# Attention with six places instead of four for the exponentials, and the output projection's weights loaded in two pieces

## The chip, the cores and the metric

The kernel runs as one program on all 8 cores of a Trainium2 chip; each core works on one of the 8 sequences of the batch, and no core waits for another. The time is the device time in microseconds of the slowest core. Engines: TensorE (PE, its weight load PEld), VectorE (DVE), ScalarE (ACT), GpSimd (POOL) and SyncE (SP), which only issues DMAs here.

## What is computed

Two pre-norm layers on `x` of 8 x 2048 x 1024. Layer 0 is a state-space mixer and a mixture of 8 experts; layer 1, which the change touches, is attention with a distance bias and a low-rank feed-forward:

```python
x = x + _L0_attn_ref(_layernorm(x), ...)
x = x + _L0_ffn_ref(_layernorm(x), ...)
x = x + _L1_attn_ref(_layernorm(x), Wqkv, bqkv, Wout, bout)
x = x + _L1_ffn_ref(_layernorm(x), U1, V1, b1, U2, V2, b2)

def _L1_attn_ref(x, Wqkv, bqkv, Wout, bout):       # 16 heads of 64
    qkv = (x @ Wqkv + bqkv).reshape(B, L, 3, n_heads, head_dim)
    q, k, v = (qkv[:, :, 0], qkv[:, :, 1], qkv[:, :, 2])
    scores = jnp.einsum('bqhd,bkhd->bhqk', q, k) / math.sqrt(head_dim)
    bias = -jnp.abs(pos[None, :] - pos[:, None])
    scores = scores + slopes[None, :, None, None] * bias[None, None]
    probs = jax.nn.softmax(scores, axis=-1)
    out = jnp.einsum('bhqk,bkhd->bqhd', probs, v).reshape(B, L, D)
    return out @ Wout + bout
```

## The kernel before

Each core holds its 2048 tokens in 16 tiles of 128. SBUF is one arena with places given by hand; DY is the start of the region that layer 1 uses, 102 KB a partition.

**Ahead of the attention** (1546 to 1645 us of the trace) the experts' outputs are combined: for each of 16 tiles SP loads yA, yB and xres (lines 1472 to 1479), VectorE adds them up and counts c_res (lines 1416 and 1421), then takes the statistics of the layer norm; ScalarE normalises, TensorE transposes into lnT, and between the tiles TensorE already does projections of head pairs 0 and 1 (pe_first_qkv, line 1621), which ScalarE evacuates (act_first_qkv). Their weights wq are loaded by POOL (line 1812) after c_res has reached 4. The order on ScalarE for a tile is: normalise the tile before, evacuate projections, evacuate the transposes, square root (line 1395), which VectorE waits for.

**The attention** handles 16 heads in 8 pairs. A unit is a head pair p and a chunk of 512 queries, u = 4p + qc, 32 in all; a step is a unit and a tile of 128 keys. Tiles of keys whose bias makes them vanish are left out, so pairs 0, 1 and 2 have 34, 44 and 58 steps and the others 64: 456 in all. Step i:

- TensorE: two score matmuls, one for each head of the pair (pe_score_step, line 1683), into pR for even i and pG for odd i. They wait for the exponential of step i-2, which read the same tile.
- ScalarE: one exponential over both heads (act_exp_step, line 1729), from pR or pG into place i % 4 of eS. It waits for the scores and, as the place was used by step i-4, for value step i-4 (pv_mm).
- VectorE: the product with the exponentiated bias from the Toeplitz tile, in place (line 1746).
- TensorE: two value matmuls (pe_value_step, lines 1700 and 1705), accumulating in pY over the unit.

TensorE's order is written out in pe_attention: for even i the scores of i and i+1, value step i-3, value step i-2, then filling: pieces of two matmuls each, projections of the next head pair (line 1577) and transposes of its values (line 1573), spread over the steps by qkv_fill; pair 7 has no filling. Where step i-3 is the last of a unit, the filling stands between the two value steps: this is called a turn here. There ScalarE copies half of pY to stA (line 1722) and VectorE the other half to stB (line 1765), and the next unit's first value step waits for both. The denominators go through DRAM and back (sp_attention), VectorE takes their reciprocal at the steps of R_STEP (line 1735), and POOL multiplies stA and stB into OT (lines 1830 and 1832).

POOL also loads wq of pair p+2 at the start of pair p, and at unit 28, when all projections are done, the output projection's weights wo (line 1827) into the place of wq. After the attention TensorE multiplies OT by wo (pe_wo, line 1857), and POOL loads the feed-forward's weights.

The places that the change touches: OT DY to 32 KB, qk 32 to 48, vt 48 to 60, eS 60 to 68, wq and wo 68 to 84, stA from 84. In the feed-forward V1 is at 32 KB, U2 at 48, V2 at 64.

Of the kernel before, what the change touches and what calls it, by code (L numbers as in the profile page):

```python
# [10 lines left out]
BF16 = mybir.dt.bfloat16  # L11
# [13 lines left out]
KB = 1024  # L25
# [201 lines left out]
U_FIRST = {}  # L227
# [71 lines left out]


FFN_AUX, AUXI = ffn_aux()

R_STEP = {min(U_LAST[u] + 14, U_LAST[u + 1] + 4): u for u in range(31)}
assert len(R_STEP) == 31 and sorted(R_STEP, key=R_STEP.get) == sorted(R_STEP)
# [2 lines left out]
def build_program():  # L307
# [6 lines left out]
    W = {}  # L314
# [10 lines left out]
    with contextlib.ExitStack() as stack:  # L325
        P = Prog(nc)
# [1194 lines left out]
        OT = P.sb_at("OT", [128, 8, T], BF16, DY)  # L1521
        qk = P.sb_at("qk", [128, 2, 2, T], BF16, DY + 32 * KB)
        vt = P.sb_at("vt", [128, 2, 16, 192], BF16, DY + 48 * KB)
        eS = P.sb_at("eS", [128, 4, 1024], BF16, DY + 60 * KB)
        wq = P.sb_at("wq", [128, 2, 8, 384], BF16, DY + 68 * KB)
        wo = P.sb_at("wo", [128, 8, 1024], BF16, DY + 68 * KB)
        stA = P.sb_at("stA", [128, 2, 512], F32, DY + 84 * KB)
        stB = P.sb_at("stB", [128, 2, 512], F32, DY + 88 * KB)
        invb = P.sb_at("invb", [128, 2, 512], F32, DY + 92 * KB)
# [159 lines left out]
        def pe_value_step(pe, j):  # L1689
            p, qc, kt, lo, hi = STEPS[j]  # L1690
            u = 4 * p + qc
            first, last = j == U_FIRST[u], j == U_LAST[u]
            if j == 0:
                pe.wait_ge(v_set, 1)
            if p == 0 and kt >= 8:
                pe.wait_ge(q_ev, qkv_index(0, "t", 1) + 1)
            pe.wait_ge(sc_al, j + 1)
            if first and u >= 1:
                pe.wait_ge(u_ev, u)
            pe.matmul(pY[:, 512 + lo:512 + hi], vt[:, p % 2, kt, 64:192],  # L1700
                      eS[:, j % 4, 512 + lo:512 + hi], start=first, stop=last,
                      skip_group_check=True)
            if first and u >= 1:
                pe.wait_ge(u_ea, u)
            pe.matmul(pY[0:65, lo:hi], vt[:, p % 2, kt, 0:65], eS[:, j % 4, lo:hi],  # L1705
                      start=first, stop=last, skip_group_check=True).then_inc(pv_mm, 1)

        def act_attention(act):
# [14 lines left out]

        def act_exp_step(act, i):
            act.wait_ge(sc_mm, i + 1)
            if i >= 4:
                act.wait_ge(pv_mm, i - 3)
            p, qc, kt, lo, hi = STEPS[i]
            act.activation(eS[:, i % 4, :].rearrange("p (h c) -> p h c", h=2)[:, :, lo:hi],  # L1729
                           pS2[i % 2][:, :].rearrange("p (h c) -> p h c", h=2)[:, :, lo:hi],  # L1730
                           AF.Exp).then_inc(sc_ex, 1)

# [4 lines left out]
        def dve_attention(dve):  # L1737
            for i in range(NSTEP + 4):
                if i < NSTEP:
                    p, qc, kt, lo, hi = STEPS[i]  # L1740
                    if i == U_FIRST[4 * p]:
                        dve.wait_ge(t_ld[p % 2], 16 * (p // 2 + 1))
                    dve.wait_ge(sc_ex, i + 1)
                    off = qc * 512 - kt * 128 + 1920
                    es = eS[:, i % 4, :].rearrange("p (h c) -> p h c", h=2)[:, :, lo:hi]
                    dve.tensor_tensor(es, es, toep[:, p % 2, :, off + lo:off + hi],  # L1746
                                      ALU.mult).then_inc(sc_al, 1)
                    if i % 2 == 1 or i == NSTEP - 1:
                        for pp, kind, b, k in QKV_FILL[i - 1] * (i % 2) + QKV_FILL[i]:
                            if k == 3:  # L1750
                                dve_qkv_evac(dve, pp, kind, b)
                if i in R_STEP:
                    dve_inverse(dve, R_STEP[i])
                if i % 2 == 1:
                    for j in (i - 2, i - 1):
                        if j in U_LAST.values():
                            dve_unit_end(dve, j)
            dve_inverse(dve, 31)
# [48 lines left out]
            sp.dma_start(out=b2_b[:], in_=W["b2"].broadcast_to([128, 1024])).then_inc(b2_ld, 16)  # L1807

        def pool_attention(pool):
            pool.wait_ge(c_res, 4)  # L1810
            for p in range(2):
                pool.dma_start(out=wq[:, p], in_=W["Wqkv"][p]).then_inc(wq_ld[p], 16)
            pool.wait_ge(l_nm[2], NT)
# [5 lines left out]
            for u in range(32):  # L1819
                p = u // 4  # L1820
# [3 lines left out]
                                   ).then_inc(wq_ld[p % 2], 16)  # L1824
                if u == 28:
                    pool.wait_ge(q_mm, len(QKV_ORDER))
                    pool.dma_start(out=wo[:], in_=W["Wout"]).then_inc(wo_ld, 16)
                pool.wait_ge(ib_ld[u % 2], 32 * (u // 2 + 1))
                sl = slice((u % 4) * 512, (u % 4 + 1) * 512)
                pool.tensor_tensor(OT[0:64, p, sl], stA[0:64, u % 2, :],  # L1830
# [13 lines left out]


        def pe_wo(pe):
            pe.wait_ge(wo_ld, 16)
            pe.wait_ge(u_ea, 32)
            pe.wait_ge(u_ev, 32)
            for tt in range(NT):  # L1850
# [4 lines left out]
                for nh in range(2):  # L1855
                    for a in range(8):
                        ins = pe.matmul(acc[tt % 3][:, nh * 512:(nh + 1) * 512],
                                        OT[:, a, tt * 128:(tt + 1) * 128],
                                        wo[:, a, nh * 512:(nh + 1) * 512],
                                        start=(a == 0), stop=(a == 7))  # L1860
                ins.then_inc(w_mm, 1)
                if tt >= 5:
# [15 lines left out]
            act_ln_tiles(act, 3, ln_tm3)  # L1878


        V1 = P.sb_at("V1", [128, 2, 4096], BF16, DY + 32 * KB)
        U2 = P.sb_at("U2", [128, 32, 256], BF16, DY + 48 * KB)
        V2 = P.sb_at("V2", [128, 2, 1024], BF16, DY + 64 * KB)
        U1 = P.sb_at("U1", [128, 8, 256], BF16, DY + 92 * KB)
        b2_b = P.sb_at("b2_b", [128, 1024], F32, DY + 84 * KB)
        PT = P.sb_at("PT", [128, 2, T], BF16, DY)
# [223 lines left out]
```

## Time and profile before

| | us |
|---|---|
| median of 3 runs | 2449.54 (2447.58 to 2449.98) |
| profiled execution | 2445.54 |
| its span, slowest core | 2444.0 |
| spans of the 8 cores | 2432.9 to 2444.0 |
| TensorE busy | 2208.4 (90%) |
| VectorE busy | 1473.8 (60%) |
| ScalarE busy | 980.9 (40%) |
| POOL busy | 336.0 (14%) |

The span is the time from the first to the last instruction of one core. Busy shares are means over stages with different limits, so the stage in question has to be read by itself: the table of stretches gives each engine's busy time in one; the timeline shows the instructions in order of start, with the idle time of the engine ahead of each, and what released it, in square brackets. "x2" is a run of instructions merged into one row.

### The profile page before, as it was taken

What the parts mean: (1) busy time and instruction counts of PE and PEld (TensorE: products, weight loads), DVE (VectorE), ACT (ScalarE), POOL (GpSimd) and SP (SyncE); (2) the same over time, 40 slices, a digit from 0 to 9 for tenths busy, and PEclk for the clock granted to TensorE, in tenths of its full rate; (3) what the DMA queues carried; (4) which work ended last, traced back from release to release, by engine and by line L of the source; (5) the groups of instructions that cost most, each with busy time, mean ns of one, the idle gap of its engine ahead of it and who ended that gap; (6) DMA issues with size and microseconds to landing.
All of it is one profiled execution on the core that took longest, in us unless ns stands there. A gap on an engine that the chain in (4) does not pass through costs nothing.

```text
span 2444.0 us, 37081 instructions; the slowest of 8 cores (2432.9 to 2444.0 us)
## 1 busy us (share of the span) xinstructions
PE 2208.4 (90%) x12043; PEld 1019.6 (42%) x12272; DVE 1473.8 (60%) x1981; ACT 980.9 (40%) x1221; POOL 336.0 (14%) x346
## 2 busy tenths in 40 slices
PE   2899997999999999999999999367899999978898
PEld 2455554444444444444444455133333333323443
DVE  5365656758666575757566533577677777777322
ACT  5455553330100101010100022265678888884665
POOL 0000000000000000000000244004211111114600
PEclk9999998999999999999999999698999999999999
DMA  5131120869999998888888565782222211125212
GB/s 160 48 57 19 23 48 1 235 138 173 167 170 172 169 156 149 154 151 153 156 151 153 140 229 204 231 278 73 64 65 64 61 40 35 48 49 135 44 55 84
DMA packets 69877, 287.26 MB, mean 118 GB/s; under 512 B 18352, under 2 KB 18624, under 8 KB 51264
## 3 DMA queue, kind: packets, MB, share of 16 engines
q0 software_dynamic: 32928, 186.97, 41.2%
q1 hardware_dynamic: 36048, 97.81, 11.9%
q8 instruction: 111, 1.82, 0.3%
q14 instruction: 70, 0.57, 0.1%
q10 hardware_dynamic: 720, 0.09, 0.0%
HBM read 395.25 MB, written 45.88 MB: 180 GB/s over the span
## 4 chain that ended last, share of the span: by engine, by line
PE 75%; DVE 7%; ACT 5%; issue 5%; DMA 5%; DVEq 2%; POOL 0%; SPq 0%; ACTq 0%; POOLq 0%
PE pR L1064 12%; PE pY L1064 12%; PE pG L1064 12%; PE pR L603 5%; ACT eS L1729 4%; PE pY L1700 3%; PE pY L1705 3%; PE pR L609 3%; PE pG L1683 2%; PE pY L1948 2%; PE pT L1577 2%; PE pS L1577 2%; PE pG L1310 2%; PE pR L1310 2%; DMA yB<-ys_rows 2%
## 5 line engine op out<-in xcount | busy, mean ns | idle before, releaser
L1746 DVE TENSOR_TENSOR eS<-eS,toep 128x1024 bf16<-128x1024 bf16 (+2 forms) x456 | 348.6, 776 | 125.1 <-ACT eS L1729 110.9
L1064 PE MATMUL pY<-wout,win 128*128 128x512 bf16 x1342 | 321.2, 379 | 2.5 <-DVE x1b L1029 1.1
L1064 PE MATMUL pR<-wout,win 128*128 128x512 bf16 x1340 | 320.5, 379 | 1.8 <-DVE wsel L1284 0.3
L1064 PE MATMUL pG<-wout,win 128*128 128x512 bf16 x1330 | 319.9, 380 | 1.9 <-DVE wsel L1284 0.2
L1729 ACT ACTIVATE eS<-pR 128x1024 bf16<-128x1024 f32 (+2 forms) x228 | 222.2, 975 | 94.4 <-PE pR L1683 79.5
L1729 ACT ACTIVATE eS<-pG 128x1024 bf16<-128x1024 f32 (+3 forms) x228 | 225.6, 989 | 18.3 <-PE pY L1705 14.1
L1284 DVE TENSOR_TENSOR wacc<-pG,wacc 128x1024 f32<-128x1024 f32 x128 | 156.8, 1225 | 108.7 <-PE pG L1064 108.2
L1284 DVE TENSOR_TENSOR wacc<-pY,wacc 128x1024 f32<-128x1024 f32 x128 | 156.8, 1225 | 100.6 <-PE pY L1064 99.7
L1284 DVE TENSOR_TENSOR wacc<-pR,wacc 128x1024 f32<-128x1024 f32 x128 | 156.8, 1225 | 87.6 <-PE pR L1064 86.4
L1064 PEld LDWEIGHTS pY<-wout,win 128*128 128x128 bf16 x1368 | 133.8, 98 | 162.6 <-issue 2.4
L1064 PEld LDWEIGHTS pR<-wout,win 128*128 128x128 bf16 x1368 | 133.6, 98 | 161.8 <-issue 1.3
L1064 PEld LDWEIGHTS pG<-wout,win 128*128 128x128 bf16 x1360 | 133.0, 98 | 161.0 <-issue 2.5
L1700 PE MATMUL pY<-eS,vt 128*128 128x512 bf16 (+3 forms) x424 | 159.2, 377 | 26.4 <-DVE eS L1746 13.3
L603 PE MATMUL pR<-lnT,ipw 128*128 128x512 bf16 x739 | 179.9, 387 | 3.0 <-ACT xcO L644 0.7
L1705 PE MATMUL pY<-eS,vt 128*65 128x512 bf16 (+2 forms) x456 | 169.0, 373 | 5.3 <-issue 3.5
L1506 POOL DMA_DIRECT2D win<-w_in x64 | 33.9, 529 | 932.7 <-PE pR L1064 299.4
L1100 ACT ACTIVATE wacc<-pR 128x1024 f32<-128x1024 f32 x22 | 22.6, 1028 | 269.8 <-PE pR L1064 269.8
L1683 PE MATMUL pG<-qk 64*128 64x512 bf16 (+3 forms) x456 | 88.0, 376 | 34.9 <-ACT eS L1729 34.4
L1830 POOL TENSOR_TENSOR OT<-stA,invb 64x512 bf16<-64x512 f32 x32 | 44.4, 1387 | 453.8 <-DMA invb<-inv 453.8
L603 PEld LDWEIGHTS pR<-lnT,ipw 128*128 128x128 bf16 x768 | 71.4, 99 | 83.2 <-issue 14.5
L1100 ACT ACTIVATE wacc<-pG 128x1024 f32<-128x1024 f32 x21 | 21.5, 1026 | 208.4 <-PE pG L1064 208.4
L1978 ACT ACTIVATE Hs<-pY,b 128x512 bf16<-128x512 f32 x128 | 87.2, 690 | 42.2 <-PE pY L1948 40.8
(307 smaller groups left out, 3096.4 us busy)
## 6 DMA issues: line engine op xcount, KB each, us to landing
win<-w_in POOLq DMA_DIRECT2D x64, 1024.0 KB, 10.7
wout<-w_outT POOLq DMA_DIRECT2D x64, 1024.0 KB, 15.3
toep<-toep SPq DMA_DIRECT2D x8, 1984.0 KB, 10.3
xs<-x SPq DMA_DIRECT2D x16, 512.0 KB, 4.7
yA<-ys_rows SPq DMA_DIRECT2D x16, 512.0 KB, 8.2
yB<-ys_rows SPq DMA_DIRECT2D x16, 512.0 KB, 9.0
invb<-inv SPq DMA_DIRECT2D x64, 128.0 KB, 2.9
out<-xres SPq DMA_DIRECT2D x16, 512.0 KB, 2.6
```

The lines of the kernel that those rows point to most:

```text
L603: ins = pe.matmul(ps, ipw[:, m % 4, dt, :], lnT[:, dt, b * 512:(b + 1) * 512], start=(dt == 0), stop=(dt == ND - 1))
L609: ins = pe.matmul(ps, dg[:, m % 2, k, :], xraw[:, m % 2, b * 512 + k:b * 512 + k + 512], start=(k == 0), stop=(k == 3))
L1064: ins = pe.matmul(acc[n % 3][:, nh * 512:(nh + 1) * 512], win[c % 3][:, a, dt * 128:(dt + 1) * 128], wout[c % 3][:, a, nh * 512:(nh + 1) * ...
L1284: dve.tensor_tensor(dst, acc[n % 3][:, :], wacc[:, dt, :], ALU.add).then_inc(p_dve, 1)
L1310: ins = pe.matmul(ps[:, nh * 512:(nh + 1) * 512], xgT[:, b % 3, a, :], wsel[a][:, bass.ds(halves[nh], 512)], start=(a == 0), stop=(a == 7))
L1577: ins = pe.matmul(ps[:, :], wq[:, p % 2, a, w0:w0 + 128], lnT[:, a, b * 512:(b + 1) * 512], start=(a == 0), stop=(a == 7))
L1683: ins = pe.matmul(pS2[i % 2][:, h * 512 + lo:h * 512 + hi], qk[hb:hb + 64, p % 2, 1, kt * 128:(kt + 1) * 128], qk[hb:hb + 64, p % 2, 0, qc ...
L1700: pe.matmul(pY[:, 512 + lo:512 + hi], vt[:, p % 2, kt, 64:192], eS[:, j % 4, 512 + lo:512 + hi], start=first, stop=last, skip_group_check= ...
L1705: pe.matmul(pY[0:65, lo:hi], vt[:, p % 2, kt, 0:65], eS[:, j % 4, lo:hi], start=first, stop=last, skip_group_check=True).then_inc(pv_mm, 1)
L1729: act.activation(eS[:, i % 4, :].rearrange("p (h c) -> p h c", h=2)[:, :, lo:hi], pS2[i % 2][:, :].rearrange("p (h c) -> p h c", h=2)[:, : ...
L1746: dve.tensor_tensor(es, es, toep[:, p % 2, :, off + lo:off + hi], ALU.mult).then_inc(sc_al, 1)
L1978: act.activation(Hs[:, j % 4, :], pY[:, (j % 2) * 512:(j % 2) * 512 + 512], AF.Gelu_apprx_tanh, bias=b1[:, fs:fs + 1]).then_inc(v1_ge, 1)
```

## The change

eS gets six places of 2 KB instead of four, so it ends at 72 KB; the exponential of step i waits for value step i-6. wq moves to 72 to 84 KB. This place overlaps more of the combine's buffers, and POOL waits for c_res 5 instead of 4 ahead of the first loads of wq. wo no longer fits behind eS: its first six eighths (wo6) go where wq was, the last two (wo2) to 32 to 36 KB, the queries of the even head pairs, after a wait for the last scores that read them. TensorE waits for both pieces. V1, U2 and V2 move up by 4 KB.

```diff
+NES = 6
@@
-        eS = P.sb_at("eS", [128, 4, 1024], BF16, DY + 60 * KB)
-        wq = P.sb_at("wq", [128, 2, 8, 384], BF16, DY + 68 * KB)
-        wo = P.sb_at("wo", [128, 8, 1024], BF16, DY + 68 * KB)
+        eS = P.sb_at("eS", [128, NES, 1024], BF16, DY + 60 * KB)
+        wq = P.sb_at("wq", [128, 2, 8, 384], BF16, DY + 72 * KB)
+        wo6 = P.sb_at("wo6", [128, 6, 1024], BF16, DY + 72 * KB)
+        wo2 = P.sb_at("wo2", [128, 2, 1024], BF16, DY + 32 * KB)
@@ pe_value_step
-                      eS[:, j % 4, 512 + lo:512 + hi], start=first, stop=last,
+                      eS[:, j % NES, 512 + lo:512 + hi], start=first, stop=last,
...
-            pe.matmul(pY[0:65, lo:hi], vt[:, p % 2, kt, 0:65], eS[:, j % 4, lo:hi],
+            pe.matmul(pY[0:65, lo:hi], vt[:, p % 2, kt, 0:65], eS[:, j % NES, lo:hi],
@@ act_exp_step
-            if i >= 4:
-                act.wait_ge(pv_mm, i - 3)
+            if i >= NES:
+                act.wait_ge(pv_mm, i - NES + 1)
             p, qc, kt, lo, hi = STEPS[i]
-            act.activation(eS[:, i % 4, :].rearrange("p (h c) -> p h c", h=2)[:, :, lo:hi],
+            act.activation(eS[:, i % NES, :].rearrange("p (h c) -> p h c", h=2)[:, :, lo:hi],
@@ dve_attention
-                    es = eS[:, i % 4, :].rearrange("p (h c) -> p h c", h=2)[:, :, lo:hi]
+                    es = eS[:, i % NES, :].rearrange("p (h c) -> p h c", h=2)[:, :, lo:hi]
@@ pool_attention
-            pool.wait_ge(c_res, 4)
+            pool.wait_ge(c_res, 5)
...
                 if u == 28:
                     pool.wait_ge(q_mm, len(QKV_ORDER))
-                    pool.dma_start(out=wo[:], in_=W["Wout"]).then_inc(wo_ld, 16)
+                    pool.dma_start(out=wo6[:], in_=W["Wout"][:, 0:6, :]).then_inc(wo_ld, 16)
+                    pool.wait_ge(sc_mm, U_FIRST[28])
+                    pool.dma_start(out=wo2[:], in_=W["Wout"][:, 6:8, :]).then_inc(wo_ld, 16)
@@ pe_wo
-            pe.wait_ge(wo_ld, 16)
+            pe.wait_ge(wo_ld, 32)
...
-                                        wo[:, a, nh * 512:(nh + 1) * 512],
+                                        (wo6[:, a] if a < 6 else wo2[:, a - 6])
+                                        [:, nh * 512:(nh + 1) * 512],
@@
-        V1 = P.sb_at("V1", [128, 2, 4096], BF16, DY + 32 * KB)
-        U2 = P.sb_at("U2", [128, 32, 256], BF16, DY + 48 * KB)
-        V2 = P.sb_at("V2", [128, 2, 1024], BF16, DY + 64 * KB)
+        V1 = P.sb_at("V1", [128, 2, 4096], BF16, DY + 36 * KB)
+        U2 = P.sb_at("U2", [128, 32, 256], BF16, DY + 52 * KB)
+        V2 = P.sb_at("V2", [128, 2, 1024], BF16, DY + 68 * KB)
```

## Rows read from the trace of the kernel before

**Rows 1.** Table of stretches, head pair 7: busy us of each engine, clock, DMA.

```profile
2142.00:2219.00 77.00, 55.99 (x260) 18.37 (x263) 55.94 (x77) 65.97 (x71) 12.20 (x9) 1.00 0.21 45
```

**Rows 2.** Waits of ScalarE in the attention: us in total, times, longest.

```profile
ACT eS L1729 <- PE pY L1705: 14.1, 40, 1.3
```

**Rows 3.** Timeline, TensorE and ScalarE, a turn of pair 7 and regular pairs behind it.

```profile
2162.76 1.02 ACT L1729 ACTIVATE eS<-pG 128x1024 bf16<-128x1024 f32 x1 [0.26 <-PE pY L1705]
...
2165.01 0.59 ACT L1722 ACTIVATE stA<-pY 65x512 f32<-65x512 f32 x1 [0.31 <-PE pY L1705]
...
2165.50 1.01 ACT L1729 ACTIVATE eS<-pG 128x1024 bf16<-128x1024 f32 x1
...
2166.39 0.39 PE L1683 MATMUL pR<-qk 64*128 64x512 bf16 x2
...
2166.94 1.02 ACT L1729 ACTIVATE eS<-pR 128x1024 bf16<-128x1024 f32 x1 [0.43 <-PE pR L1683]
...
2167.86 1.02 ACT L1729 ACTIVATE eS<-pG 128x1024 bf16<-128x1024 f32 x1
...
2172.24 1.02 ACT L1729 ACTIVATE eS<-pG 128x1024 bf16<-128x1024 f32 x1 [0.26 <-PE pY L1705]
...
2173.41 0.39 PE L1683 MATMUL pG<-qk 64*128 64x512 bf16 x2 [0.51 <-ACT eS L1729]
...
2174.44 1.02 ACT L1729 ACTIVATE eS<-pG 128x1024 bf16<-128x1024 f32 x1 [0.26 <-PE pY L1705]
2174.71 0.39 PE L1683 MATMUL pR<-qk 64*128 64x512 bf16 x2
...
2181.03 1.02 ACT L1729 ACTIVATE eS<-pG 128x1024 bf16<-128x1024 f32 x1
```

**Rows 4.** Timeline, TensorE and ScalarE, a stretch of head pair 6 with transposes as filling.

```profile
2097.94 1.02 ACT L1729 ACTIVATE eS<-pR 128x1024 bf16<-128x1024 f32 x1
...
2099.07 1.02 ACT L1729 ACTIVATE eS<-pG 128x1024 bf16<-128x1024 f32 x1
...
2103.46 1.02 ACT L1729 ACTIVATE eS<-pG 128x1024 bf16<-128x1024 f32 x1
...
2104.63 0.39 PE L1683 MATMUL pG<-qk 64*128 64x512 bf16 x2
...
2106.79 0.39 PE L1683 MATMUL pR<-qk 64*128 64x512 bf16 x2
```

**Rows 5.** Groups of ScalarE, 1646 to 1831 us: busy, mean ns; idle before, releaser.

```profile
L1729 ACT ACTIVATE eS<-pG 128x1024 bf16<-128x1024 f32 (+3 forms) x67 | 61.4, 917 | 8.1 <-PE pY L1705 7.8
```

**Rows 6.** Waits of VectorE in the attention: us in total, times, longest.

```profile
DVE eS L1746 <- DMA toep<-toep: 11.4, 1, 11.4
DVE rct L1735 <- DMA dent<-den: 7.8, 2, 4.8
```

**Rows 7.** Timeline of POOL (its two weight loads) and of VectorE (multiplies).

```profile
1572.04 1.16 POOL L1812 DMA_DIRECT2D wq<-Wqkv  x2 [27.94 <-DVE xres L1421]
...
2169.06 0.59 POOL L1827 DMA_DIRECT2D wo<-Wout  x1
...
2187.25 5.14 DVE L1746 TENSOR_TENSOR eS<-eS,toep 128x1024 bf16<-128x1024 bf16 x5 [0.22 <-ACT eS L1729]
```

**Rows 8.** Line 1812, the first two loads of wq: from issue to landing.

```profile
DMA to landing us min/median/max: 12.6/15.1/17.6
```

**Rows 9.** The chain that ended last, 1566 to 1600 us: start, us, what.

```profile
1576.81 20.31 DMA yB<-ys_rows
```

**Rows 10.** Timeline of TensorE and ScalarE around the first projection.

```profile
1585.29 4.68 PE L1621 MATMUL pR<-lnT,wq 128*128 128x512 bf16 x15 [0.45 <-issue]
1595.02 1.01 PE L562 MATMUL pS<-ident,ln_tm 128*128 128x128 bf16 x8 [5.06 <-ACT ln_tm L554]
...
1597.05 0.20 ACT L1395 ACTIVATE sd<-ve 128x1 f32<-128x1 f32 x1
```

**Rows 11.** DMA issues from 2168 to 2171 us: KB written, us to landing.

```profile
wo<-Wout POOLq DMA_DIRECT2D x1, 2048.0 KB, 13.9
```

## Prediction

> **What bounds the kernel now.** I read the page first: its costliest groups show that the attention stage has two groups of exponentials (line 1729), one writing from PSUM tile pR (even steps) and one from pG (odd steps), and that both have little idle time before them in which ScalarE waits for TensorE. The table of stretches says how full the stage is: in the last head pair (2142 to 2219 us) TensorE is busy 56 of 77 us, ScalarE 66, VectorE 56 [rows 1]. So there ScalarE is the fullest engine, and even it has 11 us to spare. The waits of ScalarE come next: most of them are for score matmuls, but 14.1 us, in 40 waits, are for the value matmul of line 1705 [rows 2]. Only this kind can be the wait for a free place in eS: exponential i waits until value step i-4 is done. For even i that step stands ahead of the scores in TensorE's order and is always done; for odd i it is the first value step behind them. With six places exponential i waits for value step i-6, which for both parities stands ahead of its scores. The wait then never ends last.
>
> Next the timeline of one turn and the steps behind it [rows 3]. The odd exponential starts at 2172.24; its PSUM tile is free and the next odd scores start at 2173.41 (1.17 later); four value matmuls follow, and the second of them releases the next odd exponential at 2174.44 (1.03 later). 1.17 + 1.03 = 2.20 us for two steps: this loop sets the time of a regular pair of steps in head pair 7. ScalarE alone would take 2 x 0.92 (2166.94 to 2167.86 is back to back).
>
> **What comes next when that wait is gone.** Scores to their exponential, with ScalarE free, is 0.55 (2166.39 to 2166.94). Odd scores to the next even scores, through four value matmuls, is 1.30 (2173.41 to 2174.71). So two loops are left. Odd exponential, odd scores, odd exponential: 1.17 + 0.55 = 1.72, under ScalarE's 1.84. And a longer one over two pairs, by TensorE's order: odd exponential, odd scores (1.17), even scores of the next pair (1.30), their exponential (0.55), the odd one behind it (0.92): 3.94 for two pairs, 1.97 each. The pairs alternate between 1.84 and 2.10. I step this through from the odd exponential that closes a turn at 0: the next ones start at 1.84, 3.94, 5.78, 7.88, 9.72, 11.82. Before, six such pairs take 13.17 (2167.86 to 2181.03 [rows 3]), 2.195 each. Gain 1.35 a unit.
>
> **The turn between units gains nothing.** From the odd exponential at 2162.76 the chain goes over the odd scores, the last value step of the unit, the copy of stA (2165.01) and only then the next odd exponential (2165.50), then 2167.86: 5.10 us [rows 3], in which no place of eS is waited for. That stays.
>
> **Head pair 7.** Three units with six regular pairs, 3 x 1.35 = 4.05, and the last with five (10.97 before, 9.72 after) 1.25: 5.3 us.
>
> **Head pairs 3 to 6** mostly have filling (projection matmuls), and there TensorE is the bound: the pair of steps costs what it issues. The wait shows only where the filling is the cheap transposes, or none. In pair 6 [rows 4] the even exponential at 2097.94 is followed by the odd one at 2099.07, 0.21 later than back to back; the odd scores wait for it. Stepping on with the same latencies through three such pairs (even scores 1.53 behind the odd ones), the odd exponentials come at 2098.86, 2101.02 and 2103.01; they had come at 2099.07, 2.2 later, and at 2103.46. Then the odd scores at 2104.63 start at 2104.18, and the full TensorE behind them carries this: the scores of 2106.79 come 0.45 earlier. One such place in each of pairs 3 to 6: 4 x 0.45 = 1.8. The pair of steps without filling at the end of each head pair gives 0.2 in the same way, 4 x 0.2 = 0.8. Sum 2.6.
>
> **Head pairs 0 to 2.** More than half of ScalarE's 14.1 us lies here (7.8 us up to 1831 us [rows 5]), but nearly all of it stands ahead of scores that TensorE's own filling delays, or shortly ahead of a step at which VectorE waits for the denominators' round trip through DRAM: by chance also 7.8 us, in two waits [rows 6]. What is won before such a wait is lost in it. The start is covered too: VectorE's first multiply waits 11.4 us for the Toeplitz tile [rows 6]. I take 0.5 (bounds 0 and 3).
>
> **POOL's normalisation** (two instructions a unit) slows VectorE's multiply: five of them take 5.14 us from 2187.25 [rows 7], where five at 0.69 would be 3.45; if two stood beside POOL's work, these took (5.14 - 3 x 0.69) / 2 = 1.5 each. With six places nothing more is buffered here, since TensorE's order ties score i+2 to value step i-2 anyway. After the change POOL's work falls up to 0.5 us later behind the turn; it costs between 0 and 0.5 us a unit against the sum. I take 0.1 a unit, -0.4 over pair 7, and keep -2 for the range. The Trainium skill, page SBUF - State Buffer, says in its summary of rules for kernel authors that VectorE with two SBUF inputs and GpSimd reading SBUF exclude each other for whole instructions; the 1.5 us of a multiply beside POOL [rows 7] agrees that they get in each other's way. Where the rule speaks against this change: a multiply that now starts sooner may run into POOL's instruction and stand for all of it, which is rival C.
>
> **wq one c_res later.** POOL's first two loads (1572.04 [rows 7]) wait for one more tile, 4.9 us. They landed after 12.6 and 17.6 us [rows 8], the second 18.1 after the first one's issue, in a stretch where yB of tile 7 (issued 1576.81, landed 20.31 later) ends the chain [rows 9]. The first projection started at 1585.29, right after wq[0] had landed at 1584.7, took 4.68, and then TensorE stood until 1595.02 [rows 10]. With the load at 1576.9 it lands at 1589.5 and the projection ends at about 1594.3: hidden. For the transfers the order changes, the bytes don't: tiles 5 and 6 land about 2.3 us earlier, tile 7 at the same 1597.1, as wq is through at 1576.9 + 18.1 = 1595.0. Cost 0; bounds -1 (the tiles earlier) and +4 (rival E). Behind it stand POOL's bias adds, which wait for a later load anyway.
>
> **wo in two pieces.** POOL issues two in place of one at 2169.06, 0.59 us each [rows 7]; the new wait in between is for scores long done; what is queued behind it on POOL is the normalisation of the next unit, which waits for its DMA. The one piece landed 13.9 us after its issue [rows 11], at 2183; TensorE wants the weights when head pair 7 ends, at 2219: 36 us of cover. Same bytes, same number of matmuls. 0. If the cover were gone it would cost the half us of the second issue. V1, U2 and V2 only move by 4 KB, with the same waits: 0.
>
> **Sum:** 5.3 + 2.6 + 0.5 - 0.4 = 8.0 us. The profiled execution took 2445.54 us (span 2444.0, 1.5 around it), so one like it would take 2437.5. It lies 4.0 under the median of 2449.54; the gain is the same on all cores, so the median goes to 2449.5 - 8.0 = 2441.5. A measurement of this kernel can tell about 0.2%, 4.9 us, from no change.
>
> **Rivals.**
> A (forecast, 0.60): as worked out; own range 2438.5 to 2444.
> B (0.13): only pair 7 gains. For it: pairs 3 to 6 are bound by TensorE at nearly every pair of steps, and a small lead is easily given back in the next turn. 5.3 - 0.4 = 4.9: 2444.6, at the limit of what can be told.
> C (0.08): VectorE behind POOL becomes the bound in pair 7. In each unit one value step waits for a multiply that takes 0.8 longer (1.5 - 0.69) and passes most of it on: 4 x 0.7 = 2.8 less, 2441.5 + 2.8 = 2444.3; if pairs 3 to 6 gain nothing either (2.6), 2446.9. For it the 5.14 [rows 7]; against it, that VectorE has 21 of 77 us idle [rows 1].
> D (0.09): the long loop doesn't bind (TensorE starts the even scores sooner than 1.30) and ScalarE runs back to back at 1.84: 23 regular pairs x 0.355 = 8.2 instead of 5.3: 2438.5.
> E (0.05), the other side: wq[0] lands too late. TensorE does the projection ahead of tile 5's transposes, ScalarE evacuates both ahead of the square root of tile 6, which ran at 1597.05 [rows 10] and which VectorE wants at 1598.4; from there each us is lost in the chain of c_res, the spills and the Toeplitz load. It decides from a landing past about 1591; a us lost for each us of landing beyond, it makes the kernel slower only past 1591 + 8 = 1599, over 22 us after the issue in place of 12.6 (yB beside it took 20.3 [rows 9]). At 27 us, 1603.9: 2449.5 - 8 + 12.9 = 2454.4. The Trainium skill (DMA: Bandwidth & Descriptors, Queues, rings and completion order) has each DMA engine take packets from its queues in turn, which speaks for equal shares and against such a delay; that wq[0] took 12.6 us while SP's queue was full agrees.
> F (0.05): it doesn't do what it says: the releaser is only inferred, and the odd exponential waits for something else at the same moment (PSUM results seen later than I take). Gain 0 to 2: 2448.5.
>
> **Chances.** Faster by over 0.2%: A 0.57, B 0.06, C 0.02, D 0.09: 0.74. Slower by over 0.2%: most of E, 0.04. Within: what is left of A 0.03, B 0.07, C 0.06, E 0.01, and F 0.05: 0.22. The range, 2437.0 to 2447.5, takes in A, B, C and D and leaves out E, F and the far ends of the unknown costs (some 0.15).
>
> **What would show it.** In the changed profile no exponential waits for line 1705 any more. Odd exponentials of pair 7 stand 1.84 and 2.10 apart in turn, not 2.20; the turn still takes 5.1; head pair 7 gets 5 us shorter, pairs 3 to 6 0.6 each; wq lands at about 1589.5 and the first Toeplitz tile at the same time as before. Wrong would be: pairs at 2.2 with another releaser, a longer turn, or a later first multiply.

## The result, and the profile after

The changed kernel takes 2441.38 us (median of 9 runs; the kernel before took 2449.98 in the same comparison), a ratio of 0.9968 with a 95% interval of 0.9957 to 0.9978: 0.3% faster. The forecast was 2441.5. The profiled execution took 2445.02 us. Some runs of every kernel fall in a slower state: here and below the medians are over all runs, the ratios and intervals over the fast ones alone, whose medians here are 2449.28 and 2441.24, 8.0 apart.

Page of the kernel after: the span, the busy time of each engine (us, share, count), and the group of the odd exponentials (busy, mean ns, idle before and its main releaser).

```profile
span 2443.5 us, 37081 instructions; the slowest of 8 cores (2426.5 to 2443.5 us)
...
PE 2209.4 (90%) x12043; PEld 1019.3 (42%) x12272; DVE 1473.6 (60%) x1981; ACT 974.1 (40%) x1221; POOL 336.3 (14%) x347
...
L1732 ACT ACTIVATE eS<-pG 128x1024 bf16<-128x1024 f32 (+3 forms) x228 | 225.3, 988 | 0.6 <-PE pG L1686 0.4
```

The slowest core's span went from 2444.0 to 2443.5 only, though the medians differ by 8.6. A single span is a poor witness here: in the executions of this study the cores reach the first exponential 8 to 13 us apart, in good part as the experts ahead of it end at other times, and the slowest core of this profile is the one that was latest there. In the mean of the eight cores the first multiply starts at 1655.9, where before it was 1651.5: 3.3 us of this came up to the end of the experts, which the change doesn't touch, and 1.0 in the combine. So the mean span is only 3.1 us shorter (2435.1 against 2438.2), though the attention is 7.1 shorter. The stages are therefore compared by themselves, each as the mean of the eight cores. The next table is worked out from the traces: a head pair lasts from its predecessor's last value step to its own (pair 0 from the first multiply), us.

| head pair | 0 | 1 | 2 | 3 | 4 | 5 | 6 | 7 | sum | behind it, to the end |
|---|---|---|---|---|---|---|---|---|---|---|
| before | 48.4 | 62.5 | 69.5 | 77.7 | 77.9 | 77.4 | 77.2 | 71.4 | 562.0 | 224.7 |
| after | 48.0 | 63.4 | 69.5 | 77.1 | 77.0 | 76.7 | 76.9 | 66.2 | 554.9 | 224.4 |

The gain is in the attention, 7.1 us: 5.2 in pair 7, 2.5 in pairs 3 to 6 (0.6, 0.9, 0.7, 0.3), and in pairs 0 to 2 nothing: pair 0 is 0.4 shorter, pair 1 0.9 longer.

Waits of ScalarE and VectorE, kernel after, 1655 to 2219 us (total, times, longest), to be read against [rows 2, 6].

```profile
ACT eS L1732 <- PE pR L1686: 99.9, 150, 10.0
ACT eS L1732 <- PE pG L1686: 10.5, 11, 3.5
...
DVE eS L1749 <- DMA toep<-toep: 12.3, 1, 12.3
DVE rct L1738 <- DMA dent<-den: 7.8, 2, 5.4
```

No exponential waits for a value matmul any more, on any of the eight cores. VectorE's waits for DMAs have not shrunk.

One thing got longer that the prediction does not have. At the end of pair 1 POOL's two instructions meet two of VectorE's multiplies, behind which VectorE evacuates the last queries of pair 2; the first scores of pair 2 wait for that. First the kernel before (core 0), then the kernel after (core 4), POOL, VectorE and TensorE, with a stretch of TensorE's clock (PEclk, the third number from the end):

```profile
1758.76 1.73 POOL L1830 TENSOR_TENSOR OT<-stA,invb 64x512 bf16<-64x512 f32 x1 [13.46 <-DMA invb<-inv]
1759.59 1.45 DVE L1746 TENSOR_TENSOR eS<-eS,toep 128x1024 bf16<-128x1024 bf16 x1 [0.22 <-ACT eS L1729]
...
1761.95 0.39 PE L1683 MATMUL pR<-qk 64*128 64x512 bf16 x2 [0.96 <-DVE qk L1589]
```

```profile
1751.54 1.26 POOL L1835 TENSOR_TENSOR OT<-stA,invb 64x512 bf16<-64x512 f32 x1 [13.20 <-DMA invb<-inv]
1751.64 3.39 DVE L1749 TENSOR_TENSOR eS<-eS,toep 128x1024 bf16<-128x1024 bf16 x2 [0.84 <-ACT eS L1732]
...
1755.94 0.39 PE L1686 MATMUL pR<-qk 64*128 64x512 bf16 x2 [1.85 <-DVE qk L1592]
...
1756.00:1760.00 4.00, 4.00 (x14) 1.29 (x16) 2.27 (x4) 1.94 (x2) 0.00 (x0) 0.57 0.00 0
```

Before, a multiply (not shown) started 0.09 ahead of POOL's first instruction, and the second one, at 1759.59, took 1.45; after, on this core, the first starts 0.10 behind POOL, two multiplies take 3.39 us, and TensorE waits 1.85 instead of 0.96. Behind that wait TensorE, which had been busy 3.96 of the 6 us up to 1756 at a grant of 1.00, was granted 0.57 in the mean of 4 us, mostly its lower level of 1.2 GHz.

The nine steps around this place (value step 73 to value step 82, of 0 to 455) take 10.6 us on every core of the three executions with the wait of four places in pair 1 (the kernel before and two of the experiments below), the multiply starting 0.04 to 0.38 us ahead of POOL. In the kernel after they take 10.6 on four cores, 11.6 on one and 13.2 to 13.3 on three, 11.7 in the mean: 1.1 us lost. Over the ten executions with four or more places and TensorE's order unchanged in pair 1 (80 cores) the split is clean: with the multiply starting no later than POOL the nine steps take 10.6 and TensorE waits 0.96 (39 cores), with the multiply 0.01 to 0.25 behind they take 11.5 to 13.4 and TensorE waits 1.85 (41 cores). What moves the multiply by these tenths of a us is not shown.

Timelines of the kernel after, ScalarE (a turn, then regular pairs) and TensorE, to be read against [rows 3].

```profile
2167.29 1.02 ACT L1732 ACTIVATE eS<-pG 128x1024 bf16<-128x1024 f32 x1
...
2169.53 0.59 ACT L1725 ACTIVATE stA<-pY 65x512 f32<-65x512 f32 x1 [0.31 <-PE pY L1708]
...
2172.38 1.02 ACT L1732 ACTIVATE eS<-pG 128x1024 bf16<-128x1024 f32 x1
...
2174.19 1.04 ACT L1732 ACTIVATE eS<-pG 128x1024 bf16<-128x1024 f32 x1
...
2176.31 1.02 ACT L1732 ACTIVATE eS<-pG 128x1024 bf16<-128x1024 f32 x1
...
2178.14 1.02 ACT L1732 ACTIVATE eS<-pG 128x1024 bf16<-128x1024 f32 x1
```

```profile
2177.47 0.39 PE L1686 MATMUL pG<-qk 64*128 64x512 bf16 x2 [0.41 <-ACT eS L1732]
...
2178.76 0.39 PE L1686 MATMUL pR<-qk 64*128 64x512 bf16 x2
```

The turn from odd exponential to odd exponential is 2167.29 to 2172.38, 5.09. Behind it they stand 1.81, 2.12 and 1.83 apart, where before it was 2.20 each time. The odd scores of 2177.47 come 1.16 behind the exponential of 2176.31, and the next even scores at 2178.76, 1.29 later, behind four value matmuls: the long loop over two pairs.

The table of stretches, pair 7 after, against [rows 1]: us, then busy time of TensorE, its weight loads, VectorE, ScalarE, POOL, clock, DMA. TensorE and VectorE do what they did in 5 us less, and ScalarE is busy 66 of 72. That last number overstates the engine's load: exponentials that show 1.02 start 0.92 apart when they are back to back (2166.94 and 2167.86 in [rows 3]). The Trainium skill, page Perfetto Trace Analysis, "DVE / Act Engine Instruction", says why: the profiler's end is the acknowledgement of the last write, and the next instruction may begin its prefetch before it; the 0.92 agrees.

```profile
2146.00:2218.00 72.00, 57.29 (x267) 18.79 (x269) 55.93 (x78) 65.85 (x72) 13.24 (x10) 1.00 0.22 45
```

The loads that the change moves. First wo in two pieces, kernel after: POOL's issue of the second piece, its landing (KB, us to landing) and TensorE's first use, against [rows 7, 11].

```profile
2175.17 0.54 POOL L1832 DMA_DIRECT2D wo<-Wout  x1
...
wo<-Wout POOLq DMA_DIRECT2D x1, 512.0 KB, 14.9
...
2219.76 3.61 PE L1862 MATMUL pY<-wo,OT 128*128 128x512 bf16 x16 [1.12 <-DVE stB L1768]
```

The second piece is there at 2190.1, 30 us early. Then wq: on the same core its two loads were issued at 1583.6 and landed after 12.0 and 17.6 us. The first projection, on core 0 of the kernel after, and the granted clock around it (there PEclk, the third number from the end of each row), against [rows 10]:

```profile
1590.87 5.92 PE L1624 MATMUL pR<-lnT,wq 128*128 128x512 bf16 x15 [7.43 <-ACT ln_tm L556]
...
1590.00:1597.00 7.00, 6.13 (x22) 2.61 (x24) 2.27 (x5) 1.44 (x3) 0.00 (x0) 0.57 0.98 245
```

### The profile page after: what moved, and what is told of

Same layout as the page of the kernel before. It is cut to its first block, busy times and chain, and to the rows that moved or that the text cites. A ratio compares the mean times of both kernels' runs of the same rounds, so it can differ in the third digit from the quotient of the medians.

```text
span 2443.5 us, 37081 instructions; the slowest of 8 cores (2426.5 to 2443.5 us)
## 1 busy us (share of the span) xinstructions
PE 2209.4 (90%) x12043; PEld 1019.3 (42%) x12272; DVE 1473.6 (60%) x1981; ACT 974.1 (40%) x1221; POOL 336.3 (14%) x347
## 4 chain that ended last, share of the span: by engine, by line
PE 74%; DVE 7%; issue 6%; ACT 5%; DMA 5%; DVEq 2%; SPq 0%; POOL 0%; ACTq 0%; POOLq 0%
PE pR L1066 12%; PE pY L1066 12%; PE pG L1066 12%; PE pR L605 4%; ACT eS L1732 4%; PE pR L611 3%; PE pY L1703 3%; PE pY L1708 2%; PE pY L1954 2%; PE pG L1312 2%; PE pR L1312 2%; PE pY L1312 2%; PE pT L1580 2%; PE pS L1580 2%; PE pR L1686 2%
## 5 line engine op out<-in xcount | busy, mean ns | idle before, releaser
L605 PEld LDWEIGHTS pR<-lnT,ipw 128*128 128x128 bf16 x768 | 71.3, 99 | 82.0 <-issue 12.5
## 6 DMA issues: line engine op xcount, KB each, us to landing
toep<-toep SPq DMA_DIRECT2D x8, 1984.0 KB, 10.6
yB<-ys_rows SPq DMA_DIRECT2D x16, 512.0 KB, 10.6
```

The costliest lines, as they stand in the source:

```text
L605: ins = pe.matmul(ps, ipw[:, m % 4, dt, :], lnT[:, dt, b * 512:(b + 1) * 512], start=(dt == 0), stop=(dt == ND - 1))
```

## The experiments

In the first group (five, layout, split, pair 7) the kernel before has a median of 2449.05 us, in the second (three, c_res 7, and two with another order) 2447.27, in the third 2452.09. All stage times are means of eight cores, as above.

**Five places.** `NES = 5` in the changed kernel, nothing else.

> Five places instead of six, in the changed kernel's layout. Theory A (the only wait that mattered was that of odd exponentials for the first value step behind their scores): value step i-5 stands ahead of the scores of both parities, so five are worth as much as six: unit of head pair 7 at 16.87 us, ratio to the kernel before 0.997, no wait of an exponential for a value matmul. Rival (depth as such absorbs jitter between ScalarE, VectorE and POOL): five give part of the gain, units of pair 7 between 17.2 and 17.9, ratio about 0.9985.

2441.48 us, ratio 0.9971 (0.9960 to 0.9981). Pairs 3 to 7: 77.3, 77.0, 76.7, 76.8, 66.8; attention 555.7. Waits of ScalarE, five places, same columns as before:

```profile
ACT eS L1732 <- PE pR L1686: 104.1, 151, 8.7
...
```

No wait for a value matmul is left. With five the exponential i waits for value step i-5, which for odd i stands in TensorE's order ahead of the scores of i. One place more is thus enough, and the sixth gives nothing that can be told: pair 7 is 0.6 us longer than in the kernel after, but it took 66.2 to 66.7 in five executions with six places there, so only 0.1 lies outside. What counts here is no depth of buffering but on which side of the scores the awaited step stands.

**Four places in the new layout.** `NES = 4`, everything else as changed: wq and wo in their new places, c_res 5, two pieces.

> Everything of the change but the places: four places, wq at 72 KB after c_res 5, wo in two pieces. Theory A: the moved parts cost 0 to 1.5 us and gain nothing: units of pair 7 at 18.27 us as before, ratio 1.000 to 1.0006; the rest of the kernel behind the attention at 222 to 227 us. Rival (the new places of the weights, or the two loads, bring part of the gain): ratio under 0.9990 or units of pair 7 under 18.2.

2448.32 us, ratio 0.9990 (0.9970 to 1.0010). The attention takes 561.1, pair 7 71.3 and pairs 3 to 6 77.8, 77.8, 77.4 and 77.2, all as before, and the old wait is back:

```profile
ACT eS L1732 <- PE pY L1708: 13.7, 39, 1.3
```

So the moves and the later load cost nothing, and the whole gain belongs to the places.

**The six places used in pair 7 only.** Below pair 7 the exponential waits as if there were four.

```diff
-            if i >= NES:
-                act.wait_ge(pv_mm, i - NES + 1)
+            if i >= 4 and (i < U_FIRST[28] or i >= NES):
+                act.wait_ge(pv_mm, i - (NES if i >= U_FIRST[28] else 4) + 1)
```

> Six places in the layout, but the exponentials of head pairs 0 to 6 keep the old wait for value step i-4; only those of pair 7 wait for i-6. Theory A: pair 7 keeps its whole gain (units 16.9 us, 71.3 to 66.2 us), pairs 3 to 6 go back to 77.7, 77.9, 77.3 and 77.2 us, and 2.5 to 3 us of the 8.6 are lost: about 2444.3, ratio 0.9977. Rival B (only pair 7 gains on the clock; what pairs 3 to 6 show is chance): ratio 0.9968 as with the whole change.

2443.79 us, ratio 0.9987 (0.9967 to 1.0006), which can't tell 2.6 us. The stages can: pairs 3 to 6 are at 77.7, 77.8, 77.4, 77.2 again, to 0.1 us those of before, and pair 7 at 66.7. The wait is there 18 times on the slowest core, 8.5 us in all, instead of 40 times and 14.1, and never in pair 7:

```profile
ACT eS L1732 <- PE pY L1708: 8.5, 18, 1.3
```

Of the gain in pairs 3 to 6, 2.5 us in sum, nothing is left; rival B, that only pair 7 gains, is refuted by the stages.

**Three places.** `NES = 3`: now both parities wait for a step behind their own scores.

> Three places, in the changed layout. Now even exponentials wait for value step i-3, the first behind their scores, and odd ones for value step i-2, the second. Theory A (a released place is the last link of the loop, as worked out): the loop of pair 7 gets two value matmuls longer, 1.17 + 1.03 + 0.44 = 2.64 us a pair of steps instead of 2.20; units of pair 7 at 20.9 us or more (turns may grow too), and the full pairs 3 to 6 get slower as well. Rival (the releaser of the odd exponentials was only inferred, something else ended at that moment): pairs in pair 7 stay at about 2.2.

2635.25 us, ratio 1.076 (1.069 to 1.083), a good deal more than was expected. Timeline of ScalarE in pair 7, three places, core 6, then two stretches (PEclk is the third number from the end) and its waits:

```profile
2311.78 1.02 ACT L1732 ACTIVATE eS<-pR 128x1024 bf16<-128x1024 f32 x1 [1.17 <-PE pY L1708]
2312.70 1.02 ACT L1732 ACTIVATE eS<-pG 128x1024 bf16<-128x1024 f32 x1
2314.89 1.02 ACT L1732 ACTIVATE eS<-pR 128x1024 bf16<-128x1024 f32 x1 [1.17 <-PE pY L1708]
...
2326.73 1.02 ACT L1732 ACTIVATE eS<-pR 128x1024 bf16<-128x1024 f32 x1 [1.82 <-PE pY L1708]
...
2330.49 1.02 ACT L1732 ACTIVATE eS<-pR 128x1024 bf16<-128x1024 f32 x1 [1.82 <-PE pY L1708]
```

```profile
2310.00:2320.00 10.00, 5.39 (x26) 1.67 (x24) 5.53 (x9) 5.99 (x7) 1.85 (x2) 1.00 0.09 28
2320.00:2400.00 80.00, 62.31 (x166) 15.36 (x166) 32.79 (x45) 40.96 (x43) 7.84 (x7) 0.51 0.17 34
...
ACT eS L1732 <- PE pY L1708: 314.5, 254, 6.8
```

Two things were missed. The pair is a loop of three terms, not two: the even exponential to the odd one (0.92), that one to the next odd scores (1.17), and those past the value step behind them to the next even exponential (1.03): 3.12, and 2311.78 to 2314.89 is 3.11. And from 2320 us on TensorE, which had been busy 5.4 of 10 us, was granted 0.51 of its clock, its level of 1.2 GHz; from there a pair takes 3.76 (2326.73 to 2330.49). This is the slowest core and the extreme: from 2290 to 2406 us the mean grant was 0.58 on it and 0.66 to 0.86 on the other cores. Pair 7 takes 112.7 us instead of 66.2, pairs 3 to 6 105.6 to 105.8. The direction supports the place loop; the size is that of the loop of three terms and the lower clock together.

**wq[0] one c_res earlier again.** Its new place still overlaps less than that of wq[1], so that the first load may go at c_res 4.

```diff
-            pool.wait_ge(c_res, 5)
             for p in range(2):
+                pool.wait_ge(c_res, 4 + p)
```

> The changed kernel, but wq[0], whose place overlaps only tiles 2 and 3, is loaded after c_res 4 again, and only wq[1] after c_res 5. Theory: if the later load of both delays the combine (tile 7 started 56.0 us after the experts' end instead of 51.4 to 55.1, last tile 94.2 instead of 93.3 in the mean), this gives back up to 1 us: last tile at 93.3, ratio 0.9964. Rival (the bytes ahead of tile 7 are the same either way, the difference was chance between executions): no change, 93.3 to 94.2 and 0.9968 within 0.0006.

Ratio 0.9981 (0.9965 to 0.9997). VectorE starts on the last tile 93.7 us after the experts' end, in the mean of the cores (before 93.3, after 94.2, five places 93.3), and the first multiply is 111.3 behind (110.8, 111.8, 110.7). There is nothing to win back: the later load was free.

**Both loads two tiles later still.** `pool.wait_ge(c_res, 7)`.

> The changed kernel, with both first loads of wq after c_res 7 instead of 5. It tests the cover of the late load. By the loading theory the loads of tiles 6 and 7 come early (tile 7 starts at 44 to 46 us after the experts' end instead of 53 to 56), wq[0] lands at 52 to 56 instead of 47, the first projection starts then, and ScalarE and VectorE stand behind it: tile 8 starts at 60 or later, the last tile at 96 to 98 instead of 93 to 94, and the kernel loses 2 to 4 us against the change. Rival (the combine is bound by transfers alone up to tile 7, and TensorE has slack): the last tile gets 5 us earlier than with the change, and the kernel faster.

2448.36 us, ratio 1.0002 (0.9981 to 1.0023): all that the places bring (attention 553.6) is lost again ahead of it. On core 1 of this kernel, wq's issues and landings, the projection, and the wait of VectorE that it causes:

```profile
L1815 POOL DMA_DIRECT2D wq<-Wqkv x2: 577/578/578, 1587.1 to 1587.7; - x2
...
DMA to landing us min/median/max: 11.2/13.2/15.2
...
1598.53 6.19 PE L1624 MATMUL pR<-lnT,wq 128*128 128x512 bf16 x16 [15.52 <-DMA wq<-Wqkv]
...
DVE rstd L1402 <- ACT sd L1397: 16.9, 1, 16.9
```

wq[0] landed 53 to 57 us after the experts' end, where it had been 39 to 42 before and 44 to 48 after. VectorE reaches the last tile at 101.6 instead of 94.2 and the first multiply at 119.4 instead of 111.8: 7.4 and 7.6 us, where 2 to 4 were expected. This is rival E, and it is real. On the core that the prediction reads the experts end at 1542.8, so the prediction's deciding point, a landing at 1591, is 48 us behind that, and its point of no gain, 1599, is 56. The changed kernel lands just ahead of the first; this one lands 5 to 9 beyond it, loses 7.5 and is even with the kernel before: about a us for each, as rival E has it. What was too low is the size in this run's own expectation.

**Another order in pair 7.** The long loop goes through TensorE's order: even scores, odd scores, two value steps. Here the first value step moves between the scores.

```diff
+                if U_FIRST[28] <= i < NSTEP - 1:
+                    pe_score_step(pe, i)
                     pe_value_step(pe, i - 3)
+                    pe_score_step(pe, i + 1)
+                else:
...
```

> The changed kernel, and in head pair 7 value step i-3 is issued between the even and the odd scores instead of behind both. It tests what is the next bound. Theory (the loop over two pairs through four value matmuls ahead of the even scores, 3.94): it is cut to 1.17 + 0.86 + 0.55 + 0.92 = 3.50, under ScalarE's 3.68, so regular pairs of pair 7 take 1.84 us each, the turn 4.6 to 4.7 instead of 5.1, a unit 15.7 instead of 16.9; head pair 7 takes 61.5 to 62.5 instead of 66.3 us, ratio to the kernel before 0.9950. Rival (what binds is the latency from exponential to scores and back, or VectorE): a unit stays between 16.5 and 16.9.

2437.99 us, ratio 0.9961 (0.9937 to 0.9985). Pair 7 takes 64.6, and pair 6, whose last value steps now stand between the first scores of pair 7, 76.0 instead of 76.7. The turn takes 4.6, as expected, but units 29 and 30 take 16.44, not 15.7 (unit 28 takes 16.08, unit 31 15.65). ScalarE, VectorE, POOL and TensorE, timelines of core 4:

```profile
2166.84 1.07 ACT L1737 ACTIVATE eS<-pG 128x1024 bf16<-128x1024 f32 x1
...
2168.65 1.09 ACT L1737 ACTIVATE eS<-pG 128x1024 bf16<-128x1024 f32 x1
...
2171.44 1.02 ACT L1737 ACTIVATE eS<-pG 128x1024 bf16<-128x1024 f32 x1 [0.66 <-PE pG L1691]
```

```profile
2166.37 1.62 POOL L1840 TENSOR_TENSOR OT<-stA,invb 64x512 bf16<-64x512 f32 x1 [16.80 <-DMA invb<-inv]
2168.05 1.62 POOL L1842 TENSOR_TENSOR OT<-stB,invb 64x512 bf16<-64x512 f32 x1
...
2167.09 1.45 DVE L1754 TENSOR_TENSOR eS<-eS,toep 128x1024 bf16<-128x1024 bf16 x1 [0.22 <-ACT eS L1737]
...
2168.47 1.76 DVE L1754 TENSOR_TENSOR eS<-eS,toep 128x1024 bf16<-128x1024 bf16 x1
...
2170.37 0.38 PE L1708 MATMUL pY<-eS,vt 128*128 128x512 bf16 x1 [0.77 <-DVE eS L1754]
...
2170.89 0.39 PE L1691 MATMUL pG<-qk 64*128 64x512 bf16 x2
```

The odd exponentials now stand 1.81 apart, back to back, until POOL's two instructions hold VectorE's multiplies: 1.45 and 1.76 us instead of 0.69. The second frees the value step of 2170.37, the odd scores stand behind that, and one pair takes 2.79. That is 0.98 longer than 1.81. A pair of 2.6 to 2.8 stands once in units 29 and 30 on every core, and it is the mechanism of rival C.

**The same with little work on POOL.** POOL multiplies only 128 of the 512 queries in units 27, 28 and 29. The other 384 queries of these units are left unnormalised: a part of the computation is left out.

```diff
+                w = 128 if 27 <= u <= 29 else 512
-                sl = slice((u % 4) * 512, (u % 4 + 1) * 512)
-                pool.tensor_tensor(OT[0:64, p, sl], stA[0:64, u % 2, :],
-                                   invb[0:64, u % 2, :], ALU.mult)
+                sl = slice((u % 4) * 512, (u % 4) * 512 + w)
+                pool.tensor_tensor(OT[0:64, p, sl], stA[0:64, u % 2, 0:w],
+                                   invb[0:64, u % 2, 0:w], ALU.mult)
...
```

> Leaves work out: as the order in pair 7 alone, but POOL normalises only 128 of the 512 queries of units 27, 28 and 29, whose turn comes in units 28 to 30. Theory (what holds these units at 16.44 us instead of 15.7 is VectorE's multiply beside POOL's, 1.45 and 1.75 us instead of 0.69, which a value step then waits for): units of pair 7 at 15.6 to 15.8, no pair of steps of 2.8 in them. Rival (the gap of 2.8 comes from TensorE's order or the DMA traffic): units stay at 16.4.

2438.19 us, ratio 0.9941 (0.9922 to 0.9959). POOL and ScalarE on core 0:

```profile
2172.15 0.96 POOL L1841 TENSOR_TENSOR OT<-stA,invb 64x128 bf16<-64x128 f32 x1 [15.73 <-DMA invb<-inv]
2173.16 0.86 POOL L1843 TENSOR_TENSOR OT<-stB,invb 64x128 bf16<-64x128 f32 x1
```

```profile
2173.68 1.07 ACT L1737 ACTIVATE eS<-pG 128x1024 bf16<-128x1024 f32 x1
...
2175.49 1.09 ACT L1737 ACTIVATE eS<-pG 128x1024 bf16<-128x1024 f32 x1
```

Units 29 and 30 take 15.55 on every core, 0.89 less, no pair of 2.6 or more is left in them, and unit 31 takes 15.09 instead of 15.65. Unit 28 keeps its 16.0: beside it POOL still does the whole of unit 26. Pair 7 takes 62.2. So the 0.9 us was POOL beside VectorE.

**The other order wherever there is little filling.** The condition becomes `U_FIRST[4] <= i < NSTEP - 1`, with no projection in the filling of i and i+1, from pair 1 on.

> As the one before, and the same order also at the pairs of steps of head pairs 1 to 6 that have no projection as filling (transposes or none). Theory: at these some 6 pairs of steps in each head pair TensorE isn't full, and the odd exponentials come sooner: 0.2 to 0.5 us for each of pairs 3 to 6, on top of the gain in pair 7; ratio 0.9945. Rival: TensorE is nearly full even there, and the two switches more between score and value matmuls cost as much as they bring: pairs 3 to 6 at 76.7 to 77.1 us as with the change.

2434.00 us, ratio 0.9942 (0.9917 to 0.9967), the fastest median of the study. Pairs 3 to 7: 76.1, 76.4, 76.0, 75.3, 64.7. As it had not been run beside the changed kernel, both were run once more, on one chip.

> The changed kernel itself, on the same chip and in the same rounds as the next, for a comparison at first hand: ratio to the kernel before 0.9968, head pair 7 at 66.2 us, units of pair 7 at 16.87 to 17.3.

> The order with value step i-3 between the two scores at all light pairs of steps, again, beside the changed kernel. Theory: attention 5 us shorter than the change (549.9 against 554.9 in the mean of the cores), ratio to the kernel before 0.9945, 5 us under the change. Rival (the 0.9942 was an easy draw, the spread between executions of the stages ahead covers it): within 0.05% of the change.

The change: 2440.69, ratio 0.9957 (0.9944 to 0.9971). With the other order: 2439.30, ratio 0.9951 (0.9937 to 0.9965). In the stages the order is 4.1 us better (attention 550.5 against 554.6), in every one of pairs 3 to 7 (76.2, 76.4, 76.0, 75.3, 64.8 against 77.4, 77.1, 76.7, 76.8, 66.3), 5.6 in sum, of which 1.5 is lost in pairs 0 to 2; in the kernel's time this pair of runs does not tell the two apart. That the order beats the change by its stages is shown, that it does so in the kernel's time is not.

## Why the prediction was right, and where its sizes were off

**Pair 7: right, mechanism and size.** Forecast 5.3 less 0.4 for POOL, so 4.9, measured 5.2 (71.4 to 66.2). The pairs alternate 1.81 to 1.83 and 2.09 to 2.12 (forecast 1.84 and 2.10). That the long loop binds, and not ScalarE alone (rival D, 8.2 us), is shown by the order experiment: with a value step between the scores the 2.12 goes, and the pairs that stand beside no turn and no instruction of POOL take 1.81.

**The turn: right.** 5.09 against 5.10.

**POOL: small in the change, as taken, near the low end of its bounds.** A full unit without POOL was forecast at 5.10 + 11.82 = 16.92 us; the undisturbed ones take 16.87, and the mean of the 24 (units 28 to 30 on eight cores) is 16.99. So POOL costs about 0.12 a unit, with 0.1 taken. What such a unit looks like when it does suffer, kernel after, core 6: POOL, then VectorE's first multiply beside it, then TensorE.

```profile
2193.24 1.25 POOL L1835 TENSOR_TENSOR OT<-stA,invb 64x512 bf16<-64x512 f32 x1 [17.54 <-DMA invb<-inv]
2194.55 1.62 POOL L1837 TENSOR_TENSOR OT<-stB,invb 64x512 bf16<-64x512 f32 x1
...
2193.38 1.67 DVE L1749 TENSOR_TENSOR eS<-eS,toep 128x1024 bf16<-128x1024 bf16 x1 [0.48 <-ACT eS L1732]
...
2196.87 0.38 PE L1703 MATMUL pY<-eS,vt 128*128 128x512 bf16 x1 [0.31 <-DVE eS L1749]
```

The multiply that starts 0.14 behind POOL's first instruction takes 1.67 and ends 0.56 after POOL's end (2195.05 and 2194.49); the next one again ends some 0.56 after POOL's second. TensorE waits 0.31 for it and the unit takes 17.14. Of the 24 units 13 take 16.90 or less: there next to nothing of this comes through. The Trainium skill, page SBUF - State Buffer, in "Summary: rules for kernel authors", has the second of two such instructions block until the first is done, and advises to schedule whichever is off the critical path; here the trace agrees: multiplies beside POOL end 0.56 behind its end in both kernels, near the 0.69 that one takes alone.

**Pairs 3 to 6: right.** Forecast 2.6, measured 2.5, and the experiment with the six places in pair 7 only puts back all of it. The forecast of 0.65 for each pair holds in the sum; pair 6 gave 0.3 and pair 4 0.9. The mechanism holds too. Compared in stretches of four steps, the mean of three executions with four places there (before, four places, six in pair 7 only) less that of four with six (after, its repetition, and the two with other loads of wq), steps 24 to 31 of each of the pairs 3 to 6 gain 0.44 or 0.45, which is the one place with transposes (0.45 forecast), and the last four steps 0.23, 0.38, 0.22 and 0.13 (0.2 forecast). No other stretch gains over 0.06; pair 6 loses 0.28 in steps 12 to 15 and pair 3 0.15 in steps 48 to 51.

**Pairs 0 to 2: wrong.** 0.5 was taken, with 0 as the lower bound. The three pairs took 180.4 us before and 180.9 after. The sum scatters by 1 to 2 us between executions, but one term in it does not: the nine steps at the end of pair 1, 10.6 us on all 24 cores with four places there, took 11.4 to 12.6 in the mean of the cores in each of the seven executions with five or six places and TensorE's order unchanged there. The prediction's rival C, VectorE held up by POOL, was priced for pair 7 alone; it costs about 1 us here, by the moment at which a multiply meets POOL. It is about what the stages, 7.1, lack against the forecast of 8.0. What else pairs 0 to 2 won or lost can't be told from the scatter.

**wo, V1, U2, V2: right, nothing**, with 30 us of cover left for the second piece.

**wq: right in the sum, wrong in three sizes.** The cost is 0, by four places in the new layout (0.9990, nothing lost) and by the earlier load (nothing won). But tile 6 landed 5 us earlier in the mean (43.1 after the experts' end, from 48.2), where 2.3 was forecast, and tile 7 1.6 later in the kernel after (54.5 from 52.9; 0.1 to 0.9 later in three other executions with this layout), where it was to land at the same time. The projection took 5.92 and not 4.68, with a granted clock of 0.57 in its stretch where it had been 0.71 in that of before (both are means over the two levels, 1.2 and 2.4 GHz; ahead of both TensorE stood at 0.50, busy 2.0 of 15 and of 10 us): it was started 1.3 us after the forecast and ran slower, and ended at 1596.8 instead of the forecast 1594.3. These terms went different ways, and that none of them can be told at VectorE's last tile (93.3 after the experts' end before, 92.8 to 94.2 in the executions with this layout) is in part luck. The margin was thin: wq[0] lands 44 to 48 us after the experts' end and the edge is at 48, 0 to 4 us on a transfer of 12.

**The sum.** 8.0 forecast; 7.1 by the stages of one execution each, 8.0 or 8.6 between the medians. The interval of the ratio is 5.4 to 10.5 us, so that the forecast time was hit to 0.1 us is luck; what is shown is the size to within 2 or 3 us, and its split over the pairs.

**The rivals.** B fell by the pair 7 experiment, D by the alternating pairs, F (it doesn't do what it says) by four and three places, in which the wait returns and grows as the order of TensorE says. C is real: 0.12 us a unit in pair 7, about 1 us at the end of pair 1, and in pair 7 it binds once the long loop is cut. E is real and was close.

## What to carry to other kernels

Before adding buffers, find for each producer on which side of its own input the awaited consumer step stands in the other engine's written order: one place more (five here) took the wait out, and the next was worth nothing. Step all loops that are left with the latencies of the trace, those that run over two iterations through an engine's order included, as they set the new time (1.97 and not 1.84). Where steps now come sooner, look for what they run into: a multiply that starts just behind POOL's instruction instead of ahead of it made nine steps 1.0 to 2.7 us longer. When a load moves later, measure its landing against the edge and not against its cover in the mean: the same load cost nothing at 44 to 48 us and 7.5 us at 53 to 57.

## What the runs showed of the hardware that was not expected

With three places TensorE, busy 5.4 of 10 us, was granted 0.51 of its clock for 80 us on end on the slowest core, and the loop of 3.11 us became one of 3.76: a latency problem on ScalarE turned into a slower TensorE on top. What a lower clock costs shows in small at the first projection, 5.92 us at a mean grant of 0.57 and 4.68 at 0.71 for the same matmuls, and behind the longer wait at the end of pair 1, where four projection matmuls took 1.71 us instead of 1.03.

POOL's instruction suffers too: the one that starts while a multiply is running takes 1.62 instead of 1.25 (2194.55 and 2193.24 above), so a collision costs both engines.
